# A five-layer graph network on one core: index lists four groups ahead, expand before the exponentials' transpose, lag 6 to 7

### What does this kernel compute?

```python
def _gatv2(x, src, dst, edge_attr, Wl, bl, Wr, br, We, att, bo):
    xl = x @ Wl.T + bl
    xr = x @ Wr.T + br
    e = edge_attr @ We.T
    m = xl[src] + xr[dst] + e
    score = jnp.where(m > 0, m, NEG_SLOPE * m) @ att
    smax = jax.ops.segment_max(score, dst, num_segments=N)
    es = jnp.exp(score - smax[dst])
    denom = jax.ops.segment_sum(es, dst, num_segments=N)
    alpha = es / (denom[dst] + 1e-16)
    out = jax.ops.segment_sum(alpha[:, None] * xl[src], dst, num_segments=N)
    return out + bo
```

### Which lines change?

Three edits, all in `stream`. The index list of group g+4 is loaded at step g (those of groups 0 to 3 ahead of the loop), where the list of group g was loaded before. In the steps with r = 2 of all layers but d, TensorE expands the next group before it transposes the exponentials, and ScalarE makes its one-hot before it copies `alpha`. The lag of layers a, b, c and e is 7 groups in place of 6; that of d stays 8.

```diff
+LEAD = 4
-    dict(name="a", heads=1, row=66, ..., eps=1e-16, lag=6),
+    dict(name="a", heads=1, row=66, ..., eps=1e-16, lag=7),
...
(the same for b, c and e; d keeps lag=8)
...
+                def indices(it, s):
+                    wait(sp, got[s], it * GOT)
+                    sp.dma_start(idxS[s][:, :], idx[:, bass.ds((it * RING + s) * GROUP, GROUP)]).then_inc(idxd[s], 16)
+
                 def feed(it, s):
                     g = it * RING + s
                     c = it * 3 + s // CG
-                    wait(sp, got[s], it * GOT)
-                    sp.dma_start(idxS[s][:, :], idx[:, bass.ds(g * GROUP, GROUP)]).then_inc(idxd[s], 16)
+                    if within(g + LEAD, GROUPS):
+                        if known(g):
+                            indices((g + LEAD) // RING, (g + LEAD) % RING)
+                        else:
+                            indices(it if s + LEAD < RING else it + 1, (s + LEAD) % RING)
                     wait(sp, hots, g - 3)
...
+                for g in range(LEAD):
+                    indices(0, g)
                 rounds(sp, feed, GROUPS)
...
(ScalarE's step)
-                    if i != 3 and r == 2 and within(xc, CHUNKS):
-                        a.wait_ge(backed, xc + 1)
-                        a.activation(alpha[xs]..., psX[:, 256:256 + R], ACT.Copy).then_inc(alphad, 1)
...
                             onehot(it if s + 2 < RING else it + 1, (s + 2) % RING)
+                    if i != 3 and r == 2 and within(xc, CHUNKS):
+                        a.wait_ge(backed, xc + 1)
+                        a.activation(alpha[xs]..., psX[:, 256:256 + R], ACT.Copy).then_inc(alphad, 1)
...
(TensorE's step)
-                    if i != 3 and r == 2 and live:
-                        pe.wait_ge(exped, xc + 1)
-                        pe.sem_inc(past, 1)
-                        pe.transpose(psX[:, 256:256 + R], Ex[:, :], m["ident"][0:R, 0:R]).then_inc(backed, 1)
...
                             expand(it if s + 1 < RING else it + 1, (s + 1) % RING)
+                    if i != 3 and r == 2 and live:
+                        pe.wait_ge(exped, xc + 1)
+                        pe.sem_inc(past, 1)
+                        pe.transpose(psX[:, 256:256 + R], Ex[:, :], m["ident"][0:R, 0:R]).then_inc(backed, 1)
```

More of the change, by code:

```diff
@@ L127 @@
 LAYERS = [
-    dict(name="a", heads=1, row=66, msg=0, cols=65, dst=64, rels=1, scale=1.0, eps=1e-16, lag=6),
-    dict(name="b", heads=1, row=65, msg=0, cols=65, dst=64, rels=1, scale=1.0, eps=1e-16, lag=6),
-    dict(name="c", heads=4, row=72, msg=0, cols=68, dst=4, rels=1, scale=1.0, eps=1e-16, lag=6),
+    dict(name="a", heads=1, row=66, msg=0, cols=65, dst=64, rels=1, scale=1.0, eps=1e-16, lag=7),
+    dict(name="b", heads=1, row=65, msg=0, cols=65, dst=64, rels=1, scale=1.0, eps=1e-16, lag=7),
+    dict(name="c", heads=4, row=72, msg=0, cols=68, dst=4, rels=1, scale=1.0, eps=1e-16, lag=7),
     dict(name="d", heads=4, row=128, msg=64, cols=64, dst=68, rels=REL, scale=0.125, eps=None, lag=8),
-    dict(name="e", heads=4, row=136, msg=64, cols=68, dst=64, rels=REL, scale=1.0, eps=None, lag=6),
+    dict(name="e", heads=4, row=136, msg=64, cols=68, dst=64, rels=REL, scale=1.0, eps=None, lag=7),
 ]
@@ L1010, in step @@
                             a.activation(psA[h][0:CW, :], zero[0:CW, :], ACT.Copy).then_inc(zeroed, 1)
-                    if i != 3 and r == 2 and within(xc, CHUNKS):
-                        a.wait_ge(backed, xc + 1)
-                        a.activation(alpha[xs][:, :, :].rearrange("p h t -> p (h t)"), psX[:, 256:256 + R], ACT.Copy).then_inc(alphad, 1)
                     if r == 1 and within(xc, CHUNKS):
@@ L1024, in step @@
                             onehot(it if s + 2 < RING else it + 1, (s + 2) % RING)
+                    if i != 3 and r == 2 and within(xc, CHUNKS):
+                        a.wait_ge(backed, xc + 1)
+                        a.activation(alpha[xs][:, :, :].rearrange("p h t -> p (h t)"), psX[:, 256:256 + R], ACT.Copy).then_inc(alphad, 1)
                 onehot(0, 0)
```

### What did one profiled run look like?

How to read it: one execution, slowest core, us unless ns; L and a number is a source line. 1 busy time by engine, 2 the same in 40 slices (tenths; PEclk the granted TensorE clock), 3 DMA queues, 4 the chain that set the end, 5 groups by cost and what they waited for, 6 DMA issues and landing times. The chain is left out here.

```text
span 12464.3 us, 183522 instructions
## 1 busy us (share of the span) xinstructions
PE 7934.7 (64%) x40289; PEld 7168.0 (58%) x40290; DVE 6837.9 (55%) x12088; ACT 3607.1 (29%) x4964; POOL 7924.8 (64%) x7987
## 2 busy tenths in 40 slices
PE   2177677756777777466666656666666666666652
PEld 2166666755676776366666634565555356666642
DVE  9446666655666666444444444666666345555553
ACT  0033333322333333133333312333333133333320
POOL 0167777755777776377777715777776067777751
PEclk9867767666667666555555555566666556666665
DMA  0244444444444443333333324444443244444430
GB/s 7 80 103 104 104 103 104 103 80 95 102 101 102 102 102 81 48 60 59 59 59 60 57 63 131 110 111 110 111 109 83 94 119 108 107 108 109 108 73 16
DMA packets 1909932, 1104.61 MB, mean 89 GB/s; under 512 B 1546990, under 2 KB 1591282, under 8 KB 1908738
## 3 DMA queue, kind: packets, MB, share of 16 engines
q1 hardware_dynamic: 1654786, 719.17, 23.5%
q0 software_dynamic: 254432, 379.04, 15.5%
HBM read 1000.49 MB, written 96.52 MB: 88 GB/s over the span
## 5 line engine op out<-in xcount | busy, mean ns | idle before, releaser
L985 POOL DMA_INDIRECT es_gat<-table_e,es_idx x1568 | 1566.7, 999 | 717.4 <-issue 717.4
L985 POOL DMA_INDIRECT ds_gat<-table_d,ds_idx x1568 | 1551.7, 990 | 695.4 <-issue 477.7
L985 POOL DMA_INDIRECT bs_gat<-table_b,bs_idx x1568 | 1579.1, 1007 | 544.3 <-issue 477.4
L985 POOL DMA_INDIRECT cs_gat<-table_c,cs_idx x1568 | 1557.3, 993 | 544.8 <-issue 538.4
L985 POOL DMA_INDIRECT as_gat<-table_a,as_idx x1568 | 1553.5, 991 | 549.3 <-issue 548.7
L1235 PE MATMUL cs_psM<-cs_dst,cs_hot 128*128 128x4 f32 x3136 | 646.1, 338 | 594.0 <-DVEq L1177 293.1
L1235 PEld LDWEIGHTS cs_psM<-cs_dst,cs_hot 128*128 128x128 f32 x3136 | 632.7, 308 | 661.9 <-issue 584.9
L1235 PE MATMUL es_psM<-es_dst,es_hot 128*128 128x64 f32 x3136 | 632.7, 386 | 536.1 <-DVEq L1187 243.6
L1235 PEld LDWEIGHTS es_psM<-es_dst,es_hot 128*128 128x128 f32 x3136 | 601.5, 294 | 602.1 <-issue 527.5
L1233 PE MATMUL bs_psM<-bs_we,bs_ea 128*128 128x128 f32 x1568 | 517.7, 427 | 463.9 <-DVEq L1171 281.2
L1250 PE MATMUL ds_psA<-ds_ahot,ds_wtd 128*64 128x128 f32 x3136 | 665.1, 400 | 221.3 <-issue 90.3
(11 more groups left out here) (727 smaller groups left out, 17249.2 us busy)
## 6 DMA issues: line engine op xcount, KB each, us to landing
ds_dst<-dst_d SPq DMA_DIRECT2D x1568, 34.0 KB
as_rank<-rel_d SPq DMA_DIRECT2D x196, 256.0 KB
as_dst<-dst_a SPq DMA_DIRECT2D x1568, 32.0 KB
as_ea<-in_eaT SPq DMA_DIRECT2D x196, 256.0 KB
bs_rank<-rel_d SPq DMA_DIRECT2D x196, 256.0 KB
bs_dst<-dst_b SPq DMA_DIRECT2D x1568, 32.0 KB
bs_ea<-in_eaT SPq DMA_DIRECT2D x196, 256.0 KB
cs_rank<-rel_d SPq DMA_DIRECT2D x196, 256.0 KB, 3.2
```

The source lines that it names most:

```text
L985: g_.indirect_dma_start(gat[s][:, j, :], None, table, bass.IndirectOffsetOnAxis(ap=idxS[s][:, j:j + 1].bitcast(U32), axis=0)).then_inc(got ...
```

### How long did it take before?

| | |
|---|---|
| median of 3 runs | 12480.28 us |
| the profiled execution: its time / its span | 12466.34 / 12464.3 us |
| busy, share of the span | PE 64%, PEld 58%, DVE 55%, ACT 29%, POOL 64% |
| mean granted TensorE clock | 0.637 of full speed |
| DMA | 1104.61 MB, mean 89 GB/s |
| gathers, layers a, b, c, d, e (1568 each): mean | 991, 1007, 993, 990, 999 ns |

### Faster or slower?

Change in run time: +0.56%.

The kernel takes 12548.54 us after the change (median of 8 runs, 12522.67 to 12558.23), against 12477.2 us before (8 runs, 12460.63 to 12483.79): ratio 1.0056, 95% interval 1.0045 to 1.0067. It is 71 us slower. The profiled execution after has a span of 12560.9 us, 96.6 us over the one before; its own time, 12562.91 us, lies above those eight, so sums by layer are set against these 96.6 us.

A forecast was written before the change was run, and what follows sets the result against it. GpSimd's gathers were taken to bound the kernel; about 98 us of longer gathers and 13 us of drain made 111 us slower, cut to a likeliest 80 us. Predicted: 12560 us, range 12455 to 12640 us.

The forecast's parts named there:

- What bounds the kernel, GpSimd's issue of gathers: Where the change acts, GpSimd's gathers, 999 ns each in layer e, bound the kernel; earlier index lists remove nothing.
- Lag 7 takes away VectorE's wait for `alpha` in the steps with r = 2, and gathers beside them grow long: In r = 2 steps, `wtd` loses its 0.97 us wait for `alpha`; `ahot` starts 1 us earlier and meets gathers.
- The size, 98 us for this: Longer gathers at r = 2 over 49 chunks: 34 us each in c and e, 15 us each in a and b.
- should meet gathers as r = 3 does: With lag 7, `ahot` in r = 2 steps lengthens gathers as in r = 3, 0.7 us a chunk in c and e.
- full sum of 111 us: Longer gathers, about 98 us, plus drain, 13 us; likeliest case put at 80 us, as phases may settle otherwise.
- The drain, 13 us for one step more in four layers: The drain grows by one step, 3.25 us, in each of four layers, 13 us.
- `ahot` as the operation that holds the gather: Long gathers, up to 1.9 us against 0.94, end with VectorE's `ahot` comparison; about 85 us a layer of this.
- TensorE's and ScalarE's new orders as work with slack: The new orders move work that has slack, since VectorE waits for gathers in nearly every step.
- The way to the other side, phases that miss the gathers in more steps than before: `ahot` misses more gathers, 0.2 us saved in each of 784 groups: 12340 us, softer 12440; faster by over 0.2%: chance 0.14.

### Why was the prediction right, and where it named the wrong operation?

**What bounds the kernel, GpSimd's issue of gathers: right.** GpSimd issues them back to back in all five streams, 0.30 us apart; its idle time didn't move by more than 1.5 us in any layer. Index lists four groups ahead and nothing else took 12463.47 us against 12467.49, no difference.

**Lag 7 takes away VectorE's wait for `alpha` in the steps with r = 2, and gathers beside them grow long: right, and the main cause.** Call excess what long gathers take over their usual 0.944 us. Beside r = 2 it went from 2.0 to 75.7 us over layers a, b, c and e, of 86.5 us that all gathers gained. Lag 7 alone, with lists and orders as before, cost 78 us (12545.47 against 12467.49 us), and lag 7 with an otherwise needless wait for `alpha` at that place cost nothing (12464.68 us), so neither the longer drain nor the ring of buffers holds the cost. The engines do the same operations as before; the 71 us come from how one of VectorE's, `wtd`, now meets the gathers. The prediction saw in this only a shift by 1 us. The lost wait itself counts as well: in r = 2 of layers c and e, of the gathers that start up to 0.40 us ahead of `wtd`, 0 of 90 were long before, with the wait, and 53 of 54 after, without it.

**The size, 98 us for this: too high by a third, and uneven in parts.** Forecast were 34 us each in c and e and 15 us each in a and b; measured were 35.8 in c, 15.7 in e, 14.5 in a and 7.7 in b, 73.7 us together. The step that missed is that r = 2 "should meet gathers as r = 3 does". In e only a third of the weighings at r = 2 made a gather long: another third began 0.4 to 0.5 us after a gather's start, the rest 0.5 us or more ahead of the next one's, and both missed. The prediction cut its full sum of 111 us to 80 us because the meeting of phases might settle otherwise; it had no working for the 80, so that it came near the 71 us measured is in part luck.

**The drain, 13 us for one step more in four layers: right in kind.** It grew by 9.4 us in the profiled execution. A step more is 3.25 us, and part of it is paid by the wait for `alpha` that r = 2 no longer has: with that wait put back the drains grew by 12.8 us.

**`ahot` as the operation that holds the gather: wrong.** The prediction read that long gathers end with `ahot`, VectorE's comparison behind `wtd`. They end within it, 0.31 us before its end in the gather it read, because `ahot` follows `wtd` at once. Of the gathers that were 0.15 us or more too long before, 847 of 847 end 0.80 to 0.85 us after an operation with two SBUF inputs, and 338 of them stand in the score of layers a and b, behind an operation that isn't `wtd`. With `alpha` in PSUM, which leaves `ahot` as it was and takes one SBUF input from `wtd`, the kernel before fell from 12477.25 to 12234.4 us and the kernel after to 12237.34 us: the hold went, and with it all but 3 us of the cost of the change. That the forecast survived the error is luck: `ahot` follows `wtd` at a fixed distance, so both shift by the same amount. A cure aimed at `ahot` was not tried; by these rows it would have brought nothing.

**TensorE's and ScalarE's new orders as work with slack: right at lag 7, wrong at lag 6.** With lag 7 they add nothing that shows (71 us for the whole change, 78 us for the lag alone). With the lag put back to 6 and the new orders and lists kept, the kernel took 12497.9 us against 12467.49, 30 us more: `alpha` came later, and `wtd`, after a wait of 3.17 us in place of 0.97, started just ahead of a gather and held it.

**The way to the other side, phases that miss the gathers in more steps than before: not met.** No kernel with `alpha` in SBUF was faster than the one before by more than the noise.

Left open is why a gather that starts up to 0.4 us ahead of `wtd` is held when no wait stands before `wtd`, and not held when one does.

### What carries over to other kernels?

When GpSimd issues indirect DMAs without a pause, look at the longest of them beside VectorE's operations: if they end a fixed time after one with two SBUF inputs, that operation is on the critical path whatever its engine's load, and one input in PSUM takes it off (243 us here, 1.9%). Until that is done, a reordering of slack work can cost tens of microseconds by how the two engines meet (78 and 30 us here), and even taking a wait away can cost. To name a culprit among operations that always run together, look for a layer where they don't, or change the one property that sets them apart.

### What did the runs show of the hardware?

- A gather's issue of 0.944 us is held by a VectorE operation of 0.66 to 0.72 us with two SBUF inputs until 0.82 us after that operation's end. Beside `wtd` (0.71 us) in layers c and e, a gather that starts with it takes 0.55 us more, one that starts 0.3 us later 0.25 us more, and one that starts 0.4 us ahead of it up to 0.99 us more.
- The stretch ahead counts only if VectorE comes to the operation without a wait. In r = 2 steps of c and e before, 89 of 96 gathers started 0 to 0.3 us ahead of `wtd`, nearly all behind its wait for `alpha`, and none was long; in the same steps after, without the wait, 53 of the 54 that started up to 0.4 us ahead were long, by 0.7 to 1.0 us, and none of the 12 that started 0.42 to 0.6 us ahead was.
- A PSUM input in `wtd` took its own time from 706 to 703 ns in layers c and e, no more, and freed GpSimd altogether beside it.
